# GpSimd's order in the third stage: the group norm's power between the copies and the accumulating transfers of level 0

### Which function is being tuned?

```python
def tmaxavg(v): return 0.9 * maxpool5x5(v) + 0.1 * sumpool5x5(v) / 25
def rwpool(v):                       # softmax-weighted pooling
    e = exp(v - max(v)); return sumpool5x5(e * v) / (sumpool5x5(e) + 1e-6)

def conv_block(x):
    s = silu(w_sta @ x + b)          # 128 channels
    y1 = [s, tmaxavg(s), tmaxavg^2(s), tmaxavg^3(s)]
    y2 = [s, rwpool(s), rwpool^2(s), rwpool^3(s)]
    y = concat(silu(w_cv1 @ concat(y1)), silu(w_cv2 @ concat(y2)))   # 512 channels
    a = four depthwise 3-tap convolutions of y, then w_c1 @ a + b
    return silu(w_cvend @ (y * a) + b)

def attention(v):                    # 1024 pixels are the tokens
    q, k = v.T @ w1.T, v.T
    return (softmax(q @ k.T / 16) @ (v.T @ w2.T)).T

x = x + conv_block(group_norm(x))
x = x + attention(group_norm(x))     # this group norm's 1/sqrt is the power of the change
```

### What does the change do?

GpSimd's queue is reordered across two steps. Only round 0 of level 0 (its two copies) stays at the end of a step; rounds 1 to 7 are issued in the next step, after the group norm's power and ahead of level 1. No other engine's program changes.

```diff
-    def add_level(self, pool, i, level):
-        for n in range(ROUNDS):
+    def add_level(self, pool, i, level, first=0, end=ROUNDS):
+        for n in range(first, end):
             self.add_round(pool, i, level, n)
...
                 if chained:
+                    if attn:
+                        chain.add_level(pool, i + 1, 0, first=1)
                     chain.add_level(pool, i + 1, 1)
                     chain.add_level(pool, i + 1, 2)
                 if ahead:
                     chain.waited(pool, chain.columns_added, i + 1, 48 * LEVELS)
-                    chain.add_level(pool, i + 2, 0)
+                    chain.add_level(pool, i + 2, 0, end=1)
```

### What does the profiler show before the change?

How to read it: one execution, slowest core, us unless ns; L and a number is a source line. 1 busy time by engine, 2 the same in 40 slices (tenths; PEclk the granted TensorE clock), 3 DMA queues, 4 the chain that set the end, 5 groups by cost and what they waited for, 6 DMA issues and landing times.

```text
span 1593.9 us, 17759 instructions
## 1 busy us (share of the span) xinstructions
PE 1245.5 (78%) x6702; PEld 1051.4 (66%) x6702; DVE 1154.4 (72%) x1220; ACT 725.0 (45%) x780; POOL 301.0 (19%) x256
## 2 busy tenths in 40 slices
PE   3669887678299839994799559973998299999887
PEld 1269886456188627873688448763887288788677
DVE  7878885997399819981998379855986397797443
ACT  1257665633264326531654155334543264475243
POOL 1758585011101110111011101110011101100000
PEclk9779997789599968996799869985999699999999
DMA  7321245446415750576046613662265315600100
GB/s 272 134 53 80 82 147 161 103 96 161 97 29 124 191 126 6 119 190 139 14 114 184 137 31 84 177 148 56 56 165 151 82 35 142 154 1 1 53 1 27
DMA packets 73310, 164.23 MB, mean 103 GB/s; under 512 B 33200, under 2 KB 35888, under 8 KB 73264
## 3 DMA queue, kind: packets, MB, share of 16 engines
q0 software_dynamic: 25200, 97.11, 27.2%
q1 hardware_dynamic: 47360, 66.20, 12.5%
q10 hardware_dynamic: 704, 0.30, 0.1%
HBM read 40.80 MB, written 25.17 MB: 41 GB/s over the span
## 4 chain that ended last, share of the span: by engine, by line
DMA 30%; PE 22%; issue 16%; DVE 11%; ACT 2%; POOL 1%; POOLq 0%; DVEq 0%; ACTq 0%
PE slot L1275 12%; DMA boxes<-twos 10%; PE ps_level L1275 8%; DMA twos<-boxes 6%; DMA ahead_boxes<-twos 6%; DVE between L1533 3%; DMA twos<-ahead 3%; DMA twos<-ahead_boxes 3%; PE slot L1291 2%; DMA twos<-middle 2%; DVE a L1533 2%; DVE middle L318 1%; DVE pt_all L1537 1%; DVE f_all L1562 1%; DVE c_minus_max L1542 1%
## 5 line engine op out<-in xcount | busy, mean ns | idle before, releaser
L1275 PE MATMUL ps_level<-v_all,pt_all 128*128 128x256 f32 x1536 | 204.8, 291 | 10.1 <-DVE pt_all L1537 4.8
L1275 PEld LDWEIGHTS ps_level<-v_all,pt_all 128*128 128x128 f32 x1536 | 194.3, 196 | 15.2 <-DVE pt_all L1537 9.6
L1275 PE MATMUL slot<-f_all,k_w_hi 128*128 128x512 f32 x128 | 52.2, 534 | 181.8 <-ACT f_all L1442 162.2
L1275 PE MATMUL slot<-f_all,q_all 128*128 128x512 f32 x768 | 189.8, 397 | 0.0
L1275 PEld LDWEIGHTS slot<-f_all,k_w_hi 128*128 128x128 f32 x128 | 32.5, 267 | 196.3 <-ACT f_all L1442 164.9
L1533 DVE SCALAR_TENSOR_TENSOR a<-between,k_columns,a 128x992 f32<-128x992 f32 (+1 forms) x128 | 157.5, 1231 | 3.3 <-ACT a L1389 1.0
L1275 PEld LDWEIGHTS slot<-f_all,q_all 128*128 128x128 f32 x768 | 140.1, 188 | 28.0
L1618 DVE TENSOR_TENSOR c_shift<-gmean,c_rstd 128x2 f32<-128x2 f32 x8 | 1.3, 160 | 201.1 <-POOL c_rstd L1173 201.1
L1439 ACT ACTIVATE a<-x,c_shift,c_rstd 128x1024 f32<-128x1024 f32 x16 | 19.8, 1238 | 189.4 <-DVE c_shift L1618 189.4
L1537 DVE TENSOR_TENSOR pt_all<-slot,pt_all 128x1024 fp32r<-128x1024 f32 x64 | 77.9, 1218 | 38.5 <-ACT pt_all L1403 38.2
L1389 ACT ACTIVATE a<-between,k_columns 128x1024 f32<-128x1024 f32 x64 | 79.3, 1239 | 33.1 <-DVE between L1533 32.1
(11 more groups left out here) (198 smaller groups left out, 3005.3 us busy)
## 6 DMA issues: line engine op xcount, KB each, us to landing
levels<-x_all SPq DMA_DIRECT2D x32, 512.0 KB, 2.6
boxes<-twos POOLq DMA_DIRECT2D x28, 543.0 KB, 4.7
boxes<-twos POOLq DMA_DIRECT2D x28, 527.0 KB, 4.6
x_all<-in_x SPq DMA_DIRECT2D x8, 1024.0 KB, 13.4
f_all<-levels SPq DMA_DIRECT2D x8, 1024.0 KB, 7.7
x<-in_x SPq DMA_DIRECT2D x8, 1024.0 KB, 6.1
out<-x SPq DMA_DIRECT2D x8, 1024.0 KB, 6.0
twos<-boxes POOLq DMA_DIRECT2D x14, 561.0 KB, 4.0
```

Source lines behind the costliest of these rows:

```text
L1275: last = nc.tensor.matmul(out, lhs, rhs, start=(n == 0), stop=(n == len(parts) - 1))
```

### What were the times without the change?

| | before |
|---|---|
| median of three | 1590.08 us |
| the profiled execution | 1595.74 us, its span 1593.9 us |
| TensorE matmul busy | 1245.5 us, 78% |
| VectorE busy | 1154.4 us, 72% |
| ScalarE busy | 725.0 us, 45% |
| GpSimd busy | 301.0 us, 19% |
| mean granted TensorE clock | 0.885 of full |
| idle before VectorE's shift (line 1618), 8 times | 201.1 us |
| chain that ended last: DMA / PE / issue / DVE | 30% / 22% / 16% / 11% |

### What happened to the run time?

The kernel now needs 12.5% less time.

| | before | after |
|---|---|---|
| median | 1589.14 us (four runs) | 1393.29 us (four runs) |
| lowest to highest | 1586.7 to 1598.71 us | 1389.31 to 1394.03 us |
| the profiled execution, its span | 1595.74 us, 1593.9 us | 1393.83 us, 1391.9 us |
| mean granted TensorE clock | 0.885 | 0.949 |
| VectorE's shift idle until the power, 8 times | 201.1 us | 6.7 us |

The ratio is 0.8753, with a 95% interval of 0.8713 to 0.8793. The medians are 195.9 us apart (their quotient is 0.8767) and the two profiled spans 202.0 us, as the profiled execution of the kernel before was 6.6 us above its median.

What follows compares the result with a forecast made beforehand. The prediction took the power's place in GpSimd's queue to set the end of each of six steps, with no work removed. It summed 6 x 30 = 180 us, 1590 - 180 = 1410 us, range 1388 to 1440.

Steps and rivals of the forecast that it cites:

- The wait: In the third stage VectorE's shift, its variance ready, idles for GpSimd's power: 33.44 us in each of six steps, 201.1 us.
- its cause: The group norm's 1.0 us power is queued on GpSimd behind all eight chained level-0 transfers of a later image.
- the slack of the moved transfers: Seven level-0 transfers land near 596, their mixture runs near 603: 7 us of slack, so they stay off the path.
- the gain per step: Taken as 30 us in each of six steps; shift 32 us earlier, TensorE's projections 25.8 us earlier.
- The rival: Seven transfers beside busy VectorE and ScalarE take about 70 us, following levels slip: about 1615 us; slower by over 1%: 0.02.
- The term that was too small: The 30 us taken per step, with TensorE busy on level products until about 570.9 before starting the projections.

### Why was the prediction right, and where a term was too small?

The forecast was 1410 us (1388 to 1440), and 1393.29 us was measured. The wait, its cause and the slack of the moved transfers were as forecast; the gain per step was put too low.

**The cause.** GpSimd's queue is in order. Before, the power that makes the group norm's 1/sqrt stood behind seven level-0 rounds, each of which waits for the landing of the one before; so VectorE's shift stood idle for 32.8 to 33.4 us in each of six steps although the variance was ready. The main cause of the gain is that this wait is gone: over the eight shifts it fell from 201.1 us (199.4 in those six steps, 1.65 in the other two) to 6.7 us, by 194.4 us, where the medians are 195.9 us and the profiled spans 202.0 us apart. With the transfers left in their old place and the power alone taken out of the queue (a reciprocal on VectorE instead, which leaves out the square root), the kernel took 1397.99 us, which is 96% of the gain. With two of the seven chained transfers put back ahead of the power it took 1432.68 us, and with five of them 1525.60 us: 39.4 and 132.3 us more than the changed kernel, where VectorE's wait for the power grew by 40.6 and 132.8 us.

**Why a 1 us instruction could cost 33.** On the Trainium skill's page "DMA: Bandwidth & Descriptors", section "Anatomy of one DMA — SWDGE (gpsimd) path", the rule is that the transfer engines never wait on a semaphore: "any semaphore wait happens on the issuing sequencer before dispatch". The trace agrees: in the kernel before, GpSimd's rows of issue for these seven transfers take 0.55 to 0.89 us, and GpSimd stands idle for 2.5 to 5.8 us ahead of each, until the transfer before has landed. GpSimd was busy for only 19% of the span and its queue still held up the other engines.

**What moved did not come back as a new wait.** The prediction said that the seven transfers would land near the old distance to their reader and leave 7 us. Nearly so: the last is issued at 557.85, lands near 562.5, and the mixture starts at 568.90 without waiting. With these transfers put off by 21.9 us more, the mixture waited 15.0 us, so the slack is 6.9 us by this difference and 6.4 us by the rows.

**The rival did not happen.** It was that transfers beside busy engines would take twice as long and delay the following levels too. The median landing of the level-0 transfers is 4.6 us before and after. From round 1 to round 7 it is 31.3 us (526.51 to 557.85), and 31.2 us before (559.02 to 590.25). From the level-0 to the level-2 mixture, where the following levels' transfers run, a step takes 86.2 us instead of 87.5.

**The term that was too small.** The prediction took 30 us a step, between the 32 us by which the shift moves and the 25.8 us by which TensorE's projections move: it let TensorE's level products hold back part of the gain. That step failed, by size: a step became 33.7 us shorter in the profile (195.9 / 6 = 32.6 us by the medians). TensorE starts the projections 10.4 us after the shift (537.05 against 526.65), where before it was 4.8 us (596.73 against 591.94), and yet the level-0 mixture follows the shift by 42.25 us, as it did by 42.06 before. VectorE has 40.3 us of work in those 42 us in both kernels, so by these rows it sets their length; no run tested that by itself. TensorE could start later relative to the shift without holding it up. It waited less after that start (3.04 us for `f_all` before, no such wait after), and the granted clock was 0.83 from the shift to the mixture before and is 0.99 after; which of the two mattered was not tested. So the whole 32.6 us that the shift moved arrived at the end of the step, and none of it was held back.

**The last microsecond.** From the level-0 to the level-2 mixture a step also lost 1.25 us. TensorE's clock does not explain it. The stretch view of that piece in two steps of the kernel before, then in one of the changed kernel:

```profile
467.00:555.00 88.00, 81.19 (x448) 68.56 (x446) 77.03 (x85) 38.77 (x46) 12.43 (x16) 1.00 0.60 149
634.00:722.00 88.00, 82.53 (x446) 69.95 (x444) 77.13 (x85) 38.58 (x46) 12.46 (x16) 0.98 0.60 149
```

```profile
436.00:522.00 86.00, 80.88 (x445) 68.24 (x443) 76.52 (x83) 38.43 (x46) 12.43 (x16) 1.00 0.62 153
```

The granted clock was 1.00 and 0.98 before and is 1.00 after, and at 1.00 the piece took 87.6 us before (467.23 to 554.81). What is shorter are VectorE's waits in it. In the second step they were 2.25 us for ScalarE's `f_all` and 1.63 us for the transfers of level 2, against 1.27 and 1.38 us after; in the first it was 0.90 and 2.77 us for the transfers of levels 1 and 2, against none and 1.38 us, while its waits for TensorE were 0.9 us shorter there than after. Why these waits are shorter is open. They are a small part: 32.6 of 33.7 us are the wait for the power.

### What carries over to other kernels?

A queue that issues chained transfers, each with a wait for the one before, is taken for the whole chain, however low its busy share: keep short instructions on which other engines depend ahead of the chain or on another engine. Where an engine stands idle, ask when the input of the instruction it waits for was ready; here that was 33 us earlier, and the gap is the gain to expect as long as what is moved behind it keeps its distance to its own reader. To see whether a second engine will hold that gain back, look at which engine has no idle time between the release and the next point of the loop, not at which one starts last.

### What did the runs show that was not expected?

A single power of 128x2 elements takes 0.71 us on an idle GpSimd, but twenty in a row took 21.22 us, 1.06 us each (the median row of all 120 of them is 1.18 us long), so a delay built from such rows is half as long again as one row suggests. The same power right behind the issue of a transfer took 1.03 us.

By the Trainium skill's page "DMA: Bandwidth & Descriptors", section "Anatomy of one DMA — SWDGE (gpsimd) path", a transfer costs about 2.0 us plus its bytes over 436 GB/s, an estimate of 3.3 us for 561 KB. The trace is near that for a plain copy of this size with no other of GpSimd's transfers beside it (median 3.0 us for `twos<-ahead_boxes`), but an accumulating transfer of 544.0 KB between the same two tiles took 4.7 us.
